# TensorE's program in a loop of two rounds, the first of which only jumps ahead in it, in a fused group norm, whitening and residual kernel

**Trace summary.** The page is one execution under the profiler, slowest core; times in us unless marked ns, Lnnn a source line. Parts: engine busy times, 40 slices in busy tenths (PEclk is TensorE's granted clock), DMA queues, the critical chain, the costliest instruction groups (busy, mean ns, idle before and its releaser), DMA issues.

```text
span 75.0 us, 2319 instructions; the slowest of 8 cores (71.1 to 75.0 us)
## 1 busy us (share of the span) xinstructions
PE 51.7 (69%) x820; PEld 40.2 (54%) x820; DVE 29.6 (39%) x149; ACT 21.9 (29%) x48; POOL 2.4 (3%) x14
## 2 busy tenths in 40 slices
PE   2999744999989699509931806997999389980000
PEld 2998643889969599409921805845341275520000
DVE  0000003336044868850056086478840416692000
ACT  0610002333030803400000011057999615881000
POOL 4000035000000000000000000000000000000000
PEclk9999999999999999995598555555555555796555
DMA  0599999999999999998000000005099991999970
GB/s 0 133 222 217 298 267 287 312 315 304 340 326 325 344 296 352 319 348 330 40 0 0 0 0 0 9 4 205 13 378 353 380 355 37 346 352 351 402 267 9
DMA packets 5482, 16.57 MB, mean 221 GB/s; under 512 B 736, under 2 KB 1248, under 8 KB 5472
## 3 DMA queue, kind: packets, MB, share of 16 engines
q1 hardware_dynamic: 5040, 16.18, 64.3%
q10 hardware_dynamic: 432, 0.25, 1.6%
HBM read 10.00 MB, written 6.42 MB: 219 GB/s over the span
## 4 chain that ended last, share of the span: by engine, by line
PE 50%; DVE 14%; DMA 14%; issue 10%; SPq 1%; DVEq 1%
PE ps_ring L709 36%; DMA x_buf<-x 14%; PE ps_solve L709 8%; PE ps_ring L720 5%; DVE out_buf L580 3%; DVE gj L544 2%; DVE rinv L534 1%; DVE outer L535 1%; DVE gj L538 1%; DVE masked L410 1%; SPq L354 1%; DVE base L566 1%; SPq L348 1%; DVE a_mat L572 0%; DVE moving L423 0%
## 5 line engine op out<-in xcount | busy, mean ns | idle before, releaser
L709 PE MATMUL ps_ring<-x_buf,a_mat 32*32 32x392 f32 x256 | 15.5, 779 | 0.7 <-DVE gj L544 0.5
L692 ACT ACTIVATE out_buf<-ps_ring,fin_add 128x392 f32<-128x392 f32 x24 | 12.3, 607 | 6.0 <-PE ps_ring L709 5.8
L709 PE MATMUL ps_ring<-t_buf 128*64 128x65 f32 (+1 forms) x208 | 9.4, 253 | 3.2 <-issue 2.8
L709 PEld LDWEIGHTS ps_ring<-t_buf 128*64 128x64 f32 (+1 forms) x208 | 8.4, 165 | 3.8 <-issue 3.5
L709 PEld LDWEIGHTS ps_ring<-x_buf,a_mat 32*32 32x32 f32 x256 | 7.1, 130 | 6.0 <-issue 5.3
L665 ACT COPY turned_buf<-ps_ring 128x512 f32<-128x512 f32 x8 | 4.5, 589 | 15.5 <-PE ps_ring L720 8.4
L405 DVE COPY turned_buf<-ps_ring 128x512 f32<-128x512 f32 x4 | 2.8, 692 | 13.4 <-PE ps_ring L720 13.4
L720 PE MATMUL ps_ring<-cst,x_buf 128*128 128x128 f32 x48 | 6.5, 278 | 2.2 <-DMA x_buf<-x 2.2
L709 PE MATMUL ps_ring<-turned_buf 128*64 128x65 f32 x192 | 7.1, 225 | 0.6 <-issue 0.6
L709 PE MATMUL ps_ring<-filler 128*128 128x128 f16 x60 | 6.0, 293 | 1.5 <-DVE filler L398 1.5
L709 PEld LDWEIGHTS ps_ring<-turned_buf 128*64 128x64 f32 x192 | 6.2, 137 | 1.5 <-issue 1.4
(11 more groups left out here) (66 smaller groups left out, 39.2 us busy)
## 6 DMA issues: line engine op xcount, KB each, us to landing
out<-out_buf SPq DMA_DIRECT2D x15, 392.0 KB, 3.6
x_buf<-x SPq DMA_DIRECT2D x6, 512.0 KB, 11.9
t_buf<-xt SPq DMA_DIRECT2D x4, 520.0 KB, 16.9
x_buf<-x SPq DMA_DIRECT2D x3, 544.0 KB, 18.9
x_buf<-x SPq DMA_DIRECT2D x2, 784.0 KB, 20.0
t_buf<-xt SPq DMA_DIRECT2D x1, 650.0 KB, 6.6
t_buf<-xt SPq DMA_DIRECT2D x2, 260.0 KB, 18.2
out<-out_buf SPq DMA_DIRECT2D x2, 196.0 KB, 4.2
```

The costliest lines, as they stand in the source:

```text
L692: act.activation(dst, src, ACT.Identity, bias=bias).then_inc(finished["act"], 1)
L709: return pe.matmul(out_, lhsT, rhs, start=start, stop=stop, skip_group_check=True)
```

**Old kernel.**

- time, median of 3 runs: 75.7 us (75.7 to 76.52)
- the profiled execution: its time, its span: 76.37 us, 75.0 us (core 7)
- spans of the 8 cores: 71.1 to 75.0 us
- TensorE, matmuls (PE): 51.7 us busy, 69% of the span, 820
- TensorE, weight loads (PEld): 40.2 us, 54%
- VectorE (DVE): 29.6 us, 39%
- ScalarE (ACT): 21.9 us, 29%
- DMA: 16.57 MB, 221 GB/s over the span

**Computes.**

```python
def _zca_forward(x, weight, bias, groups=16):
    N, C, H, W = x.shape
    G = groups
    c = C // G
    M = N * H * W
    xf = jnp.transpose(x, (1, 0, 2, 3)).reshape(C, M)
    mu = jnp.mean(xf, axis=1, keepdims=True)
    xc = xf - mu
    xg = xc.reshape(G, c, M)
    cov = jnp.einsum('gim,gjm->gij', xg, xg) / M
    cov = cov + EPS * jnp.eye(c, dtype=x.dtype)        # EPS = 0.0001
    e, v = jnp.linalg.eigh(cov)
    proj = jnp.einsum('gik,gk,gjk->gij', v, jax.lax.rsqrt(e), v)
    xw = jnp.einsum('gij,gjm->gim', proj, xg).reshape(C, M)
    out = xw * weight + bias
    return jnp.transpose(out.reshape(C, N, H, W), (1, 0, 2, 3))

def _gn(v, G=32, eps=1e-05):
    B_, C_, H_, W_ = v.shape
    g = v.reshape(B_, G, C_ // G, H_, W_)
    m = jnp.mean(g, axis=(2, 3, 4), keepdims=True)
    s = jnp.var(g, axis=(2, 3, 4), keepdims=True)
    return ((g - m) / jnp.sqrt(s + eps)).reshape(v.shape)

# x: (32, 128, 56, 56) float32
x = x + _zca_forward(_gn(x), weight, bias)
```

**Change tried.** The fillers become fewer and wider (512 columns in place of 128): 16 at the start, 6 behind "spare 0" and 3 behind "turn 0 1", in place of 60 at the start. Behind the 16, TensorE's list up to piece 5 stands in a hardware loop of two rounds, cut at piece 1 and at piece 5. Each of the two parts stands under a condition on the round: in round 0 both are jumped over, in round 1 both are executed. The rest of the list follows the loop. No product of the computation changes, nor the order of those that remain.

```diff
 PE_ORDER = steps("""
-    fill 60 piece 0 spare 0 turn 0 1 2 3 gram 0 1 turn 4 5 gram 2 3 turn 6 7 gram 4 5 spare 1
+    piece 0 spare 0 fill 6 turn 0 1 fill 3 turn 2 3 gram 0 1 turn 4 5 gram 2 3 turn 6 7 gram 4 5 spare 1
     gram 6 7 piece 1 turn 8 9 stat 0 turn 10 11 gram 8 9 mu 0 cov 0 gram 10 11 spare 2 mupp 0 piece 2
     spare 3 piece 3 4 5 6
     root 0 stat 1 shift 0 mu 1 cov 1 job 0 1 2 3 mupp 1 job 4 5 6 7 8 9 10 11 12 13 14 15 root 1 shift 1
     job 16 17 18 19 20 21 22 23 24 25 26 27 28 29 30 31
 """)
+PAGE_CUTS = [("piece", 1), ("piece", 5)]
+FIRST_FILL = 16
...
-        filler = sb("filler", [P, P])
+        filler = sb("filler", [P, 2 * P])
...
             def fill(count):
 
                 pe.wait_ge(filled, 1)
-                half = filler[:].bitcast(F16)[:, 0:P]
+                half = filler[:].bitcast(F16)
                 for _ in range(count):
-                    product(ps_ring[:, TURN_BANKS - 1, 0:P], half, half)
+                    product(ps_ring[:, TURN_BANKS - 1], half[:, 0:P], half)
...
-            for kind, *a in PE_ORDER:
-                if kind == "turn":
-                    turn(*a)
...
+            def play(order):
+                for kind, *a in order:
+                    if kind == "turn":
+                        turn(*a)
...
+            fill(FIRST_FILL)
+            cuts = [PE_ORDER.index(x) for x in PAGE_CUTS]
+            with pe.Fori(0, 2) as n:
+                for lo, hi in zip([0] + cuts, cuts):
+                    with pe.If(n > 0):
+                        play(PE_ORDER[lo:hi])
+            play(PE_ORDER[cuts[-1]:])
```

More of the change, by code:

```diff
@@ L821, in apply @@
                 ins.then_inc(applied, 1)
-            for kind, *a in PE_ORDER:
-                if kind == "turn":
-                    turn(*a)
[L826 to L847, removed]
+            def play(order):
+                for kind, *a in order:
+                    if kind == "turn":
+                        turn(*a)
+                    if kind == "piece":
+                        piece(*a)
+                    if kind == "spare":
+                        spare(*a)
+                    if kind == "gram":
+                        gram(*a)
+                    if kind == "stat":
+                        sample_sums(*a)
+                    if kind == "mu":
+                        join_mu(*a)
+                    if kind == "cov":
+                        join_cov(*a)
+                    if kind == "mupp":
+                        join_mupp(*a)
+                    if kind == "root":
+                        join_root(*a)
+                    if kind == "shift":
+                        join_shift(*a)
+                    if kind == "fill":
+                        fill(*a)
+                    if kind == "job":
+                        apply(*a)
+            fill(FIRST_FILL)
[5 more added lines that the diff above has]
+            play(PE_ORDER[cuts[-1]:])
 def columns(by_rows):
```

**Effect.** Run time went up by 11.8%.

| | before | after |
|---|---|---|
| time, median of 10 runs each, in turn on one chip | 76.74 us (75.70 to 77.47) | 85.58 us (84.54 to 86.72) |
| ratio, with 95% interval | | 1.118 (1.108 to 1.127) |
| profiled execution, span of its slowest core | 75.0 us | 83.9 us |
| spans of the 8 cores | 71.1 to 75.0 us | 81.3 to 83.9 us |
| products, and as many weight loads | 820 | 785 |

The kernel became slower by 11.8%, with 35 products fewer. Some executions of each kernel have one die at a lower clock and take some per cent longer; the times given are medians over all executions and the ratios are worked out without the disturbed ones, so a ratio is not quite the quotient of the two times.

What follows compares the result with a forecast made beforehand. TensorE's sums over all input were taken to bound the kernel up to 38 us. 75.7 - 4.1 (stall and slow products) + 1.1 (0.8 jumps, 0.3 fillers and branches) = 72.7 us, between 71.0 and 76.5 us.

Steps and rivals of the forecast that it cites:

- TensorE's sums over the input set everything behind them: Up to 38 us TensorE bounds the kernel; VectorE's chain, the jobs and the stores start only after its sums over all input.
- The 2.81 us of "issue" at 31 us are a page of instructions that comes late behind the loads: TensorE's stall read as the fifth page coming late through DMA engines kept full by loads; fetching early removes 2.8 us.
- the reading of a page's end: At TensorE's long stall: pages of 234 or somewhat more instructions, so the fourth would end about there, behind some 507 products.
- The gain is 4.1 us: On TensorE: 2.8 us of stall, 1.0 us on the 83 products behind it, perhaps 0.3 us of the short stall.
- The jumps cost 0.8 us, as the sequencer is back at about 10 us: Start of TensorE's list: two fetches through filling queues may bring the sequencer back later; 0.8 us taken off as an estimate.
- my rival case: Each jump's fetch waits 4 to 6 us behind loads, later pages still late, end near 79 us; slower given 0.15.
- Behind the gap: TensorE's work after the jumps: fillers and branches were charged 0.3 us.

**Why the prediction was wrong.**

The prediction was 72.7 us, between 71.0 and 76.5 us, with 0.70 for faster; 85.58 us was measured, 11.8% slower than before. The main cause: in round 0 TensorE's sequencer stands at each forward jump until the page of the target has come, and the two waits follow one another, 10.05 us from 1.9 us on and 7.6 us from 12.0 us on. TensorE's first product on data came at 20.48 us in place of 7.8 us. With the jumps alone taken out of the changed kernel (loop run for its second round only) the ratio to the kernel before was 0.980 (77.12 us against 78.22 us); with them it is 1.118.

Step by step:

- *TensorE's sums over the input set everything behind them.* Right. They ended at 48.1 in place of 38.1 us, 10.0 us later, and the span grew by 8.9 us. Of the 1.1 us that came back behind them, 0.7 us is one step of eight products of the solve, which took 1.88 us before and 1.17 us after.
- *The 2.81 us of "issue" at 31 us are a page of instructions that comes late behind the loads.* Right. Before the change no instruction packet started between 24 and 31.4 us and one between 31.4 and 32.4 us, when TensorE already stood; it took 0.9 us, and TensorE was at work again 1.4 us behind its end:

```profile
q8 instruction: 1, 0.02, 5.7%
```

  With the later pages fetched early the 132 products around the stall took 4.37 us in place of 8.96 us, and no instruction packet fell between 26 and 60 us. TensorE stood there for 2.0 to 3.1 us on all eight cores before and on none after. In the changed kernel itself these products start at 43.7 us, when the loads are over, and in a run whose loop had one more short condition, and whose pages came by four packets between 26 and 60 us, they took 4.38 us too; so from this kernel alone the stall might have gone because the loads had. With all loads held back until TensorE returned, and the signalling product outside any condition, the 132 products took 4.37 us beside loads at 347 GB/s and with no instruction packet between 12 and 57 us: that shows the early pages at work. One count behind this step was wrong: the prediction put 507 products ahead of the stall, and the trace has 443, 886 instructions with the weight loads. By its 234 instructions for a page that is 3.8 pages, so the reading of a page's end stands.
- *The gain is 4.1 us.* About right. From the transposes "turn 2 3" to the end of the sums there were 38.1 - 12.5 = 25.6 us before and 48.1 - 27.3 = 20.8 us after, 4.8 us less. I had charged the products behind the stall at 39 ns; all 132 took 33 ns each (4.37 us / 132). With all loads held until TensorE was back, and the product that signals it outside any condition, the loads began 10.4 us later and the span grew by 6.3 us only (the time by 7.8 us, median against median).
- *The jumps cost 0.8 us, as the sequencer is back at about 10 us.* This is the step that failed. I let the two jumps cost little more than the slack, with no row behind it. In the profile before, the 2.81 us stall is, as I read it, only the part of a page's wait that was left over when the sequencer ran into it: the page's packet started 0.4 us into the stall, where the first jump of the changed kernel waited 7.6 us for its packet. So the fetch must have been asked for earlier; the trace does not show when. A jump shows the wait whole. In the changed kernel the two came to 15.6 to 17.7 us (cores 0 and 7), and TensorE was ready for piece 0 at 20.4 us, 10 us after the instant up to which the jumps would have been free.
- *What makes the jumps dear is the loads.* This stood in my rival case (4 to 6 us for each fetch behind the loads, 79 us), and it is only half of it; that case also had the pages behind still late, which they were not. With every load held back the two jumps still took 3.5 and 5.0 us, 8.5 us together. With only the constants and piece 0 under way they took 5.9 and 4.7 us. So about 8.5 us are the jumps' own, and 7 to 9 us more are the wait behind the loads. The trace shows where: on the slowest core the two jumps waited 7.6 + 3.4 = 11.0 us until their instruction packets started, against 0.9 + 0.6 = 1.5 us with every load held back, and what followed took 6.6 and 7.0 us. Even without loads the sequencer is back only at about 10.4 us. The Trainium skill ("Runtime: NRT & Kernel Launch", Instruction fetch mechanics) says that a taken branch to a page outside the window forces a DMA fetch before execution goes on; these branches of 3.5 to 10.05 us agree.
- *Behind the gap.* I had priced nine fillers and the branches at 0.3 us. TensorE ran no product from 7.1 to 20.5 us; the granted clock was 1.00 up to 12 us, 0.55 from 12 to 14 us and 0.50 from 14 to 24 us, and piece 0 with its spare block took 2.41 us in place of 1.41 us. The six fillers behind it took 2.74 us. Before the change such time was lost in waits for x in any case; now x had long landed, so all of it counted. From piece 0's first product to "turn 2 3" it was 27.3 - 20.5 = 6.8 us in place of 12.5 - 7.8 = 4.7 us.

The sum that holds: piece 0 later by 12.7 us, then 2.1 us more up to "turn 2 3", 4.8 us back up to the end of the sums, 1.1 us back behind it: 12.7 + 2.1 - 4.8 - 1.1 = 8.9 us, the growth of the span.

What stays open is when the pages fetched by jumps are used later. They were with two jumps (6 instruction packets in all) and again with a product executed in both rounds at the head of the loop (6). With a third, short conditional part at the head of the loop there were 11 packets and late pages came back, whether the loads were held or not (ratio 1.160 where they were not held, and there the late page was an earlier one, with the 132 products unbroken in 4.38 us); with a single jump to the fifth page there were 8. That pages were fetched a second time is read from these counts; no packet names its page. Whether that is the additional taken jump or the place of the code in its pages was not separated.

**What to carry to other kernels.**

A stall of a few microseconds at a page of instructions is the remainder of a wait that was partly hidden; a jump made to fetch the page early pays the wait whole, once for each jump and one after the other. Before such a loop goes in, work out how long the engine can do without new instructions, and compare with 3.5 to 5 us for a jump when no load is under way and 6.5 to 10 us behind full queues, as measured here. Fewer instructions ahead of the critical stretch (35 products less, no jumps) gave a ratio of 0.980 (0.971 to 0.989); whether that is more than 2% is open.

**What the runs showed of the hardware that was not expected.**

- A jump to a page that is not there cost 3.5 us for the first and 5.0 us for the second with no load in the DMA engines. During the first, from 1.9 to 5.3 us, one instruction packet moved, with a DMA share of

```profile
q8 instruction: 1, 0.02, 1.9%
```

  that is 0.019 x 16 x 3.4 = 1.0 us on one engine. Two thirds of that wait are not transfer: 0.9 us ahead of the packet and some 1.4 us behind it. With the loads it was up to 10.05 us, of which 7.6 us lay ahead of the packet, 0.9 us were the packet and about 1.4 us came behind it; behind the late page of the kernel before it was 1.4 us too.
- Later pages can stay while earlier ones are executed: the changed kernel fetched ahead, jumped back and then ran from 26 to 60 us without a packet on the instruction queue, at full pace. The Trainium skill ("Runtime: NRT & Kernel Launch", Instruction fetch mechanics) says: "Prefetch is purely sequential — there's no instruction cache that benefits from spatial locality." If that held for TensorE, pages fetched ahead by a jump would be of no use after the jump back. The trace does not agree: the whole run moved 6 instruction packets, as many as with no jump at all, and with all loads held until TensorE was back the 132 products took 4.37 us beside loads at 347 GB/s, with no instruction packet between 12 and 57 us.
- It is fragile: with one more short condition in the loop the kernel moved 11 packets in place of 6, and a late page of 1.66 us came back.
